# Pair scores of 512 groups on one core: scaled-weight scores in two parts, whole-array transposes in some quads, another order at the end

## The diff under test

Half of the member scores now go ahead of the wait for GpSimd's products and the second ring scores; the other half stays behind them. The transposes that are made in odd quads are whole-array transposes, not four column tiles each. The early fetch of rows goes out in three parts, one per quad, and the late one in two. At the end, the last gates come ahead of the first-order sums, ScalarE weighs the last rows earlier, VectorE's first-order steps come behind the last product, one copy is gone, and the mask `group_of` is built near the start.

```diff
-                def fetch(quads, steps, done, pieces):
+                def fetch(steps, g, r0, r1, done):
                     for h in range(2):
                         sp.wait_ge(s_gateout[h], 16 * GATE_DMAS * ((steps + 1 - h) // 2))
-                        sp.wait_ge(s_sumout[h], sums_out(quads - 2 + h))
-                    for place, rows in pieces:
-                        sp.dma_start(place, rows).then_inc(done, 16)
+                        sp.wait_ge(s_sumout[h], sums_out(STEP * steps - 2 + h))
+                    for place, rows in ((all_gates, gate_rows), (all_sums, sum_rows)):
+                        sp.dma_start(place[r0:r1, g, :], rows[P * g + r0:P * g + r1, :]).then_inc(done, 16)
...
-                    if quad == FETCH_EARLY:
-                        sp.wait_ge(s_hidden, quad + 1)
-                        fetch(quad, quad // STEP - 1, s_early,
-                              [(dst[:, 0:FG - 1, :], rows[0:whole, :].rearrange("(g p) w -> p g w", p=P))
-                               for dst, rows in ((all_gates, gate_rows), (all_sums, sum_rows))])
+                    sp.wait_ge(s_hidden, quad + 1)
+                    if FETCH_EARLY <= quad < FETCH_EARLY + FG - 1:
+                        fetch(FETCH_EARLY // STEP - 1, quad - FETCH_EARLY, 0, P, s_early[quad - FETCH_EARLY])
+                    if quad == FETCH_EARLY + FG - 1:
+                        fetch(FETCH_EARLY // STEP, FG - 1, 0, LATE - STEP_B, s_late)
                     if quad == QUADS - STEP + 1:
...
-                            sp.dma_start(dst[0:LATE, FG - 1, :], rows[whole:whole + LATE, :]).then_inc(s_late, 16)
-                    sp.wait_ge(s_hidden, quad + 1)
+                        fetch(STEPS - 1, FG - 1, LATE - STEP_B, LATE, s_late)
...
                 gather_odd(0)
+                nc.gpsimd.memset(group_of[:, :, :], 1.0).then_inc(s_ident0, 1)
+                pool.wait_ge(s_ident0, 2)
...
+                nc.gpsimd.affine_select(out=groups8, in_=groups8, compare_op=ALU.is_ge, fill=0.0, base=G - 1,
+                                        pattern=[[-P, GT], [0, OCTS_BLOCK], [G, OB]], channel_multiplier=-1)
                 multiply(0)
...
                 dve.wait_ge(s_tabled, OCTS)
-                link(nc.vector.tensor_copy(firsts[:, :], firsts_table[:, :, 0]))
-                nc.vector.copy_predicated(firsts[:, :], from_end[:, :], firsts_table[:, :, 1]).then_inc(s_firsts, 1)
+                nc.vector.copy_predicated(firsts_table[:, :, 0], from_end[:, :], firsts_table[:, :, 1]).then_inc(s_firsts, 1)
...
                                                accum_out=last_stat[:, 1:2]).then_inc(s_last_stat, 1)
+                dve.wait_ge(s_masks, 1)
+                dve.wait_ge(s_by_oct, 1)
...
+                link(nc.vector.tensor_tensor(firsts_octs[:, :, :], octs, mask, ALU.mult))
+                link(nc.vector.tensor_reduce(out=stat[:, FIRST, :], in_=firsts_octs[:, :, :], axis=AX.X, op=ALU.add))
...
+                def transpose_whole(to, rows, p0, p1):
+                    return nc.tensor.transpose(to, rows[p0:p1, :], ident[p0:p1, p0:p1])
...
                     if quad + 2 < QUADS:
-                        transpose_quad(quad + 2)
+                        transpose_quad(quad + 2, transpose_whole if quad % 2 == 1 else transpose)
+                    fresh = quad == 0 or quad == OWN or at == 0
+                    if not fresh:
+                        make_member_scores(quad, 0, XH // 2)
                     pe.wait_ge(s_epool, quad + 1)
                     make_scores(quad, 1).then_inc(s_score, 1)
                     if quad == 0:
                         pe.wait_ge(s_scaled0, CH)
-                    elif quad == OWN or at == 0:
+                    elif fresh:
                         pe.wait_ge(s_scaled, block + 1)
-                    last = make_member_scores(quad)
+                    last = make_member_scores(quad, 0 if fresh else XH // 2, XH)
...
+                for s in range(SEGS):
+                    pe.wait_ge(s_last_hidden, 2 if s == 0 else 3)
+                    make_last_gates(QUADS - 1, s).then_inc(s_last_made, 1)
                 pe.wait_ge(s_firsts, 1)
                 pe.wait_ge(s_masks, 1)
...
-                for s in range(SEGS):
-                    pe.wait_ge(s_last_hidden, 2 if s == 0 else 3)
-                    make_last_gates(QUADS - 1, s).then_inc(s_last_made, 1)
...
                         nc.scalar.activation(here[:, 0:MEMBER], by_member[:, 0:MEMBER], ACT.Tanh,
                                              bias=bias1[:, :]).then_inc(s_last_hidden, 1)
+                        act.wait_ge(s_late, 64)
+                        weigh(all_gates[0:LATE, FG - 1, :], stat[0:LATE, DEN, FG - 1:FG])
                         act.wait_ge(s_last_score, 3)
...
-                        act.wait_ge(s_late, 32)
-                        weigh(all_gates[0:LATE, FG - 1, :], stat[0:LATE, DEN, FG - 1:FG])
...
-                        act.wait_ge(s_early, 32)
+                        act.wait_ge(s_early[g], 32)
```

More of the change, by code:

```diff
@@ L99, in group_scores_program @@
     assert GATE_ROWS <= GATE_STRIDE and REST * PACK == P and BLOCKS % PACK == 0 and P == QB * BG and 2 * FG * PAIRS + MEMBER + 2 * BANK <= CH * HEAD_ROWS * CT
-    assert ROWS_FIRST < min(ROWS_DVE + ROWS_DVE_LAST) and max(ROWS_DVE) < ROWS and FETCH_EARLY < QUADS - STEP
+    assert ROWS_FIRST < min(ROWS_DVE + ROWS_DVE_LAST) and max(ROWS_DVE) < ROWS and FETCH_EARLY + FG == QUADS - STEP and FETCH_EARLY % STEP == 0
     def rows_dve(quad):
@@ L154, in group_scores_program @@
         firsts_table = sb("firsts_table", [P, TILE_ROWS, 2])
-        firsts = sb("firsts", [P, TILE_ROWS])
         group_of = sb("group_of", [P, GT, P])
@@ L182, in group_scores_program @@
         gates_of = psum("gates_of", [P, 512])
-        last_ratio = members[:, 1, 3 * P:3 * P + 2]
+        last_ratio = by_member[:, 0:2]
         s_soon, s_rows, s_const, s_w2 = sem("s_soon"), sem("s_rows"), sem("s_const"), sem("s_w2")
@@ L217, in group_scores_program @@
         s_stat, s_last_stat, s_ratio = sem("s_stat"), sem("s_last_stat"), sem("s_ratio")
-        s_early, s_late = sem("s_early"), sem("s_late")
+        s_early, s_late = [sem(f"s_early{g}") for g in range(FG - 1)], sem("s_late")
         s_last_sums = sem("s_last_sums")
@@ L264, in _ @@
                 load_heads(2, BLOCKS, s_raw_later)
-                whole = P * (FG - 1)
-                def fetch(quads, steps, done, pieces):
+                def fetch(steps, g, r0, r1, done):
                     for h in range(2):
                         sp.wait_ge(s_gateout[h], 16 * GATE_DMAS * ((steps + 1 - h) // 2))
-                        sp.wait_ge(s_sumout[h], sums_out(quads - 2 + h))
-                    for place, rows in pieces:
-                        sp.dma_start(place, rows).then_inc(done, 16)
+                        sp.wait_ge(s_sumout[h], sums_out(STEP * steps - 2 + h))
+                    for place, rows in ((all_gates, gate_rows), (all_sums, sum_rows)):
+                        sp.dma_start(place[r0:r1, g, :], rows[P * g + r0:P * g + r1, :]).then_inc(done, 16)
                 for quad in range(QUADS - 1):
                     here = hidden[0:P:CT, quad % 2, :]
-                    if quad == FETCH_EARLY:
-                        sp.wait_ge(s_hidden, quad + 1)
-                        fetch(quad, quad // STEP - 1, s_early,
-                              [(dst[:, 0:FG - 1, :], rows[0:whole, :].rearrange("(g p) w -> p g w", p=P))
-                               for dst, rows in ((all_gates, gate_rows), (all_sums, sum_rows))])
-                    if quad == QUADS - STEP + 1:
[L284 to L287, removed]
-                            sp.dma_start(dst[0:LATE, FG - 1, :], rows[whole:whole + LATE, :]).then_inc(s_late, 16)
-                    sp.wait_ge(s_hidden, quad + 1)
+                    sp.wait_ge(s_hidden, quad + 1)
[3 more added lines that the diff above has]
+                        fetch(FETCH_EARLY // STEP, FG - 1, 0, LATE - STEP_B, s_late)
+                    if quad == QUADS - STEP + 1:
+                        fetch(STEPS - 1, FG - 1, LATE - STEP_B, LATE, s_late)
                     if quad < QUADS - STEP:
@@ L368, in _ @@
                 gather_odd(0)
+                nc.gpsimd.memset(group_of[:, :, :], 1.0).then_inc(s_ident0, 1)
+                pool.wait_ge(s_ident0, 2)
+                groups8 = group_of[:, :, :].rearrange("p j (o g) -> p j o g", g=OB)
+                nc.gpsimd.affine_select(out=groups8, in_=groups8, compare_op=ALU.is_ge, fill=0.0, base=0,
+                                        pattern=[[P, GT], [0, OCTS_BLOCK], [-G, OB]], channel_multiplier=1).then_inc(s_ident0, 1)
+                pool.wait_ge(s_ident0, 3)
+                nc.gpsimd.affine_select(out=groups8, in_=groups8, compare_op=ALU.is_ge, fill=0.0, base=G - 1,
+                                        pattern=[[-P, GT], [0, OCTS_BLOCK], [G, OB]], channel_multiplier=-1)
                 multiply(0)
@@ L387, in _ @@
```

(46 more changed lines are left out.)

## What the kernel has to compute

```python
first = jnp.sum(first_embed[group][..., 0], axis=1)
v = person_embed[group]                           # 512 x 48 x 256
iu, ju = np.triu_indices(G, k=1)                  # 1128 pairs
e = v[:, iu, :] * v[:, ju, :]
h = sigmoid(einsum('bpd,dh->bph', e, W1) + b1)    # 30 hidden
a = sigmoid(einsum('bph,ho->bpo', h, W2) + b2)[..., 0]
a_hat = softmax(a, axis=1)
second = einsum('bpd,bp,d->b', e, a_hat, p)
return sigmoid(first + second) * 2.0 - 1.0
```

## Where the time went without the edit

| what | before |
|---|---|
| median of three runs | 774.6 us |
| the profiled execution: time / span | 772.51 us / 770.8 us |
| PE busy | 711.5 us (92%), 22520 matmuls |
| DVE busy | 735.4 us (95%) |
| ACT busy | 677.9 us (88%) |
| POOL busy | 696.9 us (90%) |
| early fetch of gates and sums, 1692 KB each, issue to landing | 9.7 and 13.9 us |
| late fetch, 493.5 KB each, issue to landing | 4.0 and 5.0 us |
| building `group_of` on POOL, three instructions near the end | 0.42, 0.86, 1.00 us |

### One profiled run, no edit

The page is one execution under the profiler, slowest core; times in us unless marked ns, Lnnn a source line. Parts: engine busy times, 40 slices in busy tenths (PEclk is TensorE's granted clock), DMA queues, the critical chain, the costliest instruction groups (busy, mean ns, idle before and its releaser), DMA issues.

```text
span 770.8 us, 48863 instructions
## 1 busy us (share of the span) xinstructions
PE 711.5 (92%) x22520; PEld 472.6 (61%) x22520; DVE 735.4 (95%) x441; ACT 677.9 (88%) x1675; POOL 696.9 (90%) x362
## 2 busy tenths in 40 slices
PE   3798999999999999999989999999999999999895
PEld 2454666666666666666656656666666666655563
DVE  6989999999999999999999999999999999999896
ACT  3999989999998998999889889999998999999453
POOL 7997998999999999999999999999999999999884
PEclk9999999999999999999999999999999999999999
DMA  4222222222232222222222222222223222122702
GB/s 55 48 50 37 53 50 46 52 51 44 52 58 41 54 50 41 55 49 49 48 45 52 50 52 49 49 51 47 47 48 55 47 47 52 40 53 46 228 19 58
DMA packets 21892, 40.86 MB, mean 53 GB/s; under 512 B 10068, under 2 KB 13288, under 8 KB 21688
## 3 DMA queue, kind: packets, MB, share of 16 engines
q0 software_dynamic: 10368, 28.55, 21.5%
q1 hardware_dynamic: 9872, 9.19, 4.0%
q10 hardware_dynamic: 1448, 0.01, 0.1%
HBM read 33.17 MB, written 4.48 MB: 49 GB/s over the span
## 4 chain that ended last, share of the span: by engine, by line
PE 76%; ACT 10%; issue 7%; POOL 5%; DMA 1%; DVE 0%; another core or an unknown queue 0%; POOLq 0%; DVEq 0%
PE score L566 40%; PE by_member L578 18%; PE members L539 9%; ACT scaled L713 7%; PE gates_of L589 7%; POOL pairs L353 3%; PE by_member L539 2%; POOL gathered L322 2%; ACT hidden L753 1%; ACT hidden L755 1%; DMA heads_rows<-in_table_dram,heads_idx 1%; ACT ringed L703 0%; DMA raw_soon<-in_r_group_dram 0%; POOL heads_rows L336 0%; ACT ringed L704 0%
## 5 line engine op out<-in xcount | busy, mean ns | idle before, releaser
L473 DVE TENSOR_TENSOR pairs<-members,ringed 128x3696 f32<-128x3696 f32 x128 | 512.2, 4002 | 22.4 <-ACT ringed L704 12.8
L353 POOL TENSOR_TENSOR pairs<-ringed 128x1680 f32<-128x1680 f32 (+1 forms) x128 | 477.5, 3730 | 14.2 <-ACT ringed L704 6.4
L566 PE MATMUL score<-pairs,weights 128*32 128x431 f32 x4096 | 440.8, 529 | 7.6 <-issue 5.5
L713 ACT ACTIVATE scaled<-heads,weights 128x192 f32<-128x192 f32 (+1 forms) x992 | 422.2, 635 | 0.0
L578 PEld LDWEIGHTS by_member<-ringed,scaled 128*32 128x32 f32 x12288 | 173.1, 110 | 83.1 <-issue 64.5
L566 PEld LDWEIGHTS score<-pairs,weights 128*32 128x32 f32 x4096 | 144.1, 110 | 116.8 <-issue 107.6
L322 POOL DMA_INDIRECT gathered<-in_table_dram,person_idx x186 | 180.6, 971 | 38.4 <-issue 34.7
L578 PE MATMUL by_member<-ringed,scaled 128*32 128x46 f32 (+4 forms) x12288 | 181.7, 205 | 21.3 <-issue 16.4
L479 DVE TENSOR_TENSOR pairs<-members,ringed 128x1344 f32<-128x1344 f32 (+1 forms) x128 | 191.3, 1495 | 0.0
L753 ACT ACTIVATE hidden<-score,bias 128x862 f32<-128x862 f32 x127 | 127.1, 1001 | 18.3 <-PE score L566 17.9
L539 PEld LDWEIGHTS members<-ident,gathered 128*32 128x32 f32 x4096 | 115.1, 111 | 37.4 <-issue 22.2
(11 more groups left out here) (88 smaller groups left out, 92.5 us busy)
## 6 DMA issues: line engine op xcount, KB each, us to landing
gathered<-in_table_dram,person_idx POOLq DMA_INDIRECT x186, 3.6
sum_rows<-hidden SPq DMA_DIRECT2D x124, 17.6 KB
gate_rows<-gates SPq DMA_DIRECT2D x124, 11.8 KB
gate_rows<-gates SPq DMA_DIRECT2D x124, 5.9 KB
scaled<-gate_rows SPq DMA_DIRECT2D x1, 1692.0 KB, 9.7
scaled<-sum_rows SPq DMA_DIRECT2D x1, 1692.0 KB, 13.9
scaled<-gate_rows SPq DMA_DIRECT2D x1, 493.5 KB, 4.0
scaled<-sum_rows SPq DMA_DIRECT2D x1, 493.5 KB, 5.0
```

What stands on the lines that cost most here:

```text
L353: nc.gpsimd.tensor_tensor(rows_of(quad, k0, ROWS + 1 - k0), repeated(ringed[:, quad % STEP, :, XH:G], ROWS + 1 - k0), ring_from(quad, k0, ...
L473: nc.vector.tensor_tensor(rows_of(quad, 1, ROWS_FIRST), repeated(here[:, :, XH:G], ROWS_FIRST), ring_from(quad, 1, ROWS_FIRST), ALU.mult). ...
L566: last = nc.tensor.matmul(score[CT * t:CT * (t + 1), quad % 2, s, 0:BANK], weights[:, c, :], pairs[:, quad % 2, c, t, s * BANK:(s + 1) * B ...
L713: last = nc.scalar.activation(to, by, ACT.Copy, scale=weights[:, c, h:h + 1])
```

## Timing with the edit

Run time went down by 1.3%.

| | before | after |
|---|---|---|
| median | 774.6 us (769.75 to 780.11, five runs) | 764.81 us (763.17 to 769.25, five runs) |
| ratio to before, 95% interval | | 0.9868 (0.9832 to 0.9905) |
| profiled execution: time / span | 772.51 / 770.8 us | 769.25 / 767.5 us |

The change makes the kernel 1.3% faster, 9.8 us by the medians. The two traces hold only a third of that: the traced execution of before is 2.1 us under its median, that of after is the longest of its five.

A forecast was written before the change was run, and what follows sets the result against it. The prediction took VectorE to bound the steady part, TensorE close behind. Its terms, 3 + 3 + 2 + 1.5 - 1 = 8.5 us off 774.6, gave 766.0 us, range 759.5 to 773.

The forecast's parts named there:

- VectorE sets the pace: Steady part: VectorE is busy for 293.0 of 300 us, its products untouched by the change, with TensorE following closely behind.
- The steady part: Whole-array transposes and member scores in two parts, before the late stretches: together minus 3 us.
- VectorE's 7 us of idle time per 300: Steady part: what TensorE saves is worth at most the 7 us per 300 that VectorE still idles.
- The whole-array transposes take some tenths of a us off TensorE: Every second quad's transposes: some tenths of a us less TensorE time in 63 groups, relieving only stretches where VectorE waits.
- The split fills a wait for GpSimd: Member scores in two parts: fill a GpSimd wait where one exists, otherwise delay second ring scores by half a member pass.
- the way to a loss: Later second scores release pair buffers later; VectorE waits 0.15 us every other quad, fetches stall TensorE four times; 784 us; slower 0.06.
- The early fetch in thirds: Between 700 and 740 us: one third per quad wins back about 3 us of VectorE's 4.31 us gap.
- The late fetch: TensorE's last member scores, split by a 2.83 us gap: most of the fetch goes two quads earlier, minus 2 us.
- The new end: Last product, at 766.79 though the exponential is summed by 765.01: pooling and first-order steps moved behind or ahead, minus 1.5 us.
- The masks at the start: Masks built before GpSimd's first product, where it idles 1.51 us: cost up to 1 us.
- late terms: Early fetch minus 3 us, late fetch minus 2, new end minus 1.5, masks plus 1; the larger terms were said to lie late.

## Afterwards

### Why the prediction was right in time and direction, and wrong in most of its terms

The main cause: the member scores in two parts and the whole-array transposes, together, gave the whole gain. In the kernel before with only these two put in, the time was 0.9864 of before (766.7 us against 775.92), as with the full change (0.9868). Each alone gave nothing that can be measured (0.9970 and 0.9987, both intervals hold 1), and neither did the rest of the change alone (0.9989). In the traces the pair shortens TensorE's 96 small matmuls of a quad's member scores from 1.33 to 1.16 us, 23 us over 128 quads; each part alone leaves them at 1.38 and 1.34 us. The whole-array transposes take 16 us of that back.

- **"VectorE sets the pace": not by the traces.** TensorE was 76% of the chain that ended last in the kernel before, VectorE 0%, and 28 tiny matmuls put behind each whole-array group, 14 us of TensorE's own time, lengthened the kernel with the two steady parts by 16.5 us.
- **The steady part, taken as minus 3 us: mis-sized, measured minus 9 us.** The bound that it started from, VectorE's 7 us of idle time per 300, is 16 us over 700 us and was not exceeded. The step that failed was the share taken of it: "some tenths of a us" off 63 transposes and a filled wait. It left out that TensorE's member scores were taking 1.33 us where the pair gets them to 1.16, and that TensorE stood idle for 19.5 us between 45 and 700 us in the midst of work that waited for nobody.
- **"The whole-array transposes take some tenths of a us off TensorE": wrong.** They hold it for 0.92 us where the tiled ones held it for 0.66. What comes with them is less idle time: the four kernels without them show 16.9 to 27.1 us of it, the six with them 4.0 to 9.2 us. That is not yet a gain: with them alone the idle time was 8.4 us and the time did not move.
- **"The split fills a wait for GpSimd": not the way it helps alone.** Put in alone it raised that idle time from 19.5 to 27.1 us, and VectorE's waits for second scores from 4.4 to 16.2 us, which is the delay the prediction named as the way to a loss. Only with the whole-array transposes beside it do the member scores get shorter and the time fall.
- **The early fetch in thirds, taken as minus 3 us: not shown.** VectorE's gap went from 4.31 to 2.32 us in the changed kernel. With the burst left as it was, it measured 3.35 us in one kernel's trace and nothing at the same product in another's. No run tried the fetch by itself. A part of the 4.31 us was TensorE's clock: at the end of its stop of 3.78 us it was granted half (1.2 GHz) for 3.4 us, and the ten matmuls behind it took 2.37 us; they took 1.28 in a trace where the clock stayed full.
- **The late fetch, taken as minus 2 us: the gap fits it, the time does not show it.** In the four kernels that have as many matmuls as before and the late fetch in one burst, the gap in the last member scores is 2.83, 2.24, 2.15 and 2.15 us; with as many matmuls and the fetch in two parts it is 0.32 us. But it is also gone with the fetch as before and only the two steady parts put in, so the pair takes it away too. From VectorE's last ring product to the end that kernel took 18.69 us (21.1 before, 17.66 after the change).
- **The new end, taken as minus 1.5 us: right in its step.** The last product starts 0.27 us after the exponential's sum, not 1.78. About 1 us of it shows in the length of the end, in one trace each (18.69 us with only the steady parts changed, 17.66 with all).
- **The masks at the start, taken as plus 1 us: nothing that can be measured in the times, larger in single executions.** In two of three traces with them VectorE's first product started 4 us late, behind GpSimd's product; with them alone the ratio was 1.0022 (0.9989 to 1.0055).

That the time came out is luck in its terms: they add up to 766.1 us (put down as 766.0) against 764.81 measured, because one term too small by 6 us was balanced by late terms, 5.5 us net, that by themselves came to nothing that can be measured (0.9989, with an interval down to 0.9951).

What stays open is why the two steady parts need each other. The gaps have a rhythm. In the kernel before, TensorE's gaps of over 0.3 us with nothing to wait for, between 100 and 700 us, are 25, and of the 24 distances between them, counted in matmuls, 23 lie within 2 of a multiple of 127; with the split alone it is 22 of 26. And they stand at fixed places: in all five kernels with 22520 matmuls the gap behind the early fetch comes after matmul 21544, and the one in the last member scores after 22433 or 22434, though the order of the work differs. With one weight load each, 127 matmuls are 254 instructions. The instruction queue moved 2.90 MB in 177 packets, 16.4 KB each, for 45040 matmuls and weight loads, 254 to a packet if all of it is TensorE's; after the change, with 3528 of them fewer, it was 163 packets, again 254 each. That fits a TensorE that runs dry where one packet of instructions ends and the next has not landed. The Trainium skill, "Runtime: NRT & Kernel Launch", section "Instruction fetch mechanics", says that instructions arrive in blocks of 16 KiB, 256 at a time, and that crossing a block is mostly hidden; the packets' size and the spacing agree, the 19.5 us of gaps do not look hidden. The link between gap and block is an inference.

Whether the number of instructions decides was tried, with a divided answer. With 28 tiny matmuls put behind each whole-array group the count was back at that of before. The idle time stayed at 9.2 us, which speaks against it. But the member scores went from 1.16 back to 1.28 us a quad, and the runs lay 10 us apart again, as they do without whole-array transposes (9 to 12 us) and not as in the other kernels with them (2 to 6 us). How densely the instructions come was not varied by itself.

### What to carry to other kernels

Where an engine leads the chain of waits, what counts is how long it is held from one start to the next. Busy time did not show that here (8 us more in the faster kernel), and neither did idle time (8.4 us without a gain, 7.2 us with it); the time of one piece of work from first start to last did. Where two small changes touch the same stretch of such an engine, try them together before dropping either: here each alone gave 0.3% or less and the pair 1.4%. And take the spread of the runs as a reading of its own: with the whole-array transposes alone it went from some 10 to 3.3 us while the time stayed, and one trace shows no spread.

### What the runs showed of the hardware

- A VectorE instruction of one element per partition took 0.35 us while GpSimd built a mask, and 3.04 us when GpSimd's product of 3.55 us had started ahead of it; it ended with that product. Three other small VectorE instructions under the same product took 0.15 to 0.17 us. The Trainium skill, "SBUF — State Buffer", section "SBUF: two separate sides", says that a VectorE instruction with two inputs in SBUF and a GpSimd instruction that reads SBUF share a pair of ports under an exclusive lock, held for a whole instruction, so that the other fully blocks. The trace agrees for this one, which reads two tiles: 12.82 + 3.04 = 15.86 us against the product's end at 15.84. The one of 0.35 us ended at 12.60, a little before the mask instruction (12.67), so there the agreement is only rough.
- Four whole-array transposes held TensorE longer, 0.92 us, than the 32 tiled matmuls that do the same, 0.66 us, with an eighth of the matmuls.
- TensorE's gaps with nothing to wait for fell on a grid of 127 matmuls with one weight load each: 23 of 24 distances in the kernel before lie within 2 of a multiple of it.
- From 0.6 us before the end of a stop of 3.78 us TensorE's granted clock was half (1.2 GHz) for 3.4 us: the ten matmuls behind the stop took 2.37 us, 1.28 us in a trace where the clock stayed full.
- With GpSimd at 38% of the chain, 0.22 us of added TensorE work in every second quad (14 us) made the kernel 16.5 us longer: the member scores had become longer too, by 0.12 us a quad.
